# Gram products of a tile in two runs instead of four, and a ninth one-hot table for all tiles

**Profile.** One profiled execution on the slowest core, in us unless ns is written; L12 is line 12 of the kernel. 1 busy time (PEld: TensorE's weight loads), 2 busy tenths in 40 slices (PEclk: granted clock), 3 DMA queues, 4 the chain that ended last, 5 costly groups with the idle time before them and its releaser, 6 DMA issues.

```text
span 107.0 us, 3630 instructions
## 1 busy us (share of the span) xinstructions
PE 100.2 (94%) x1586; PEld 71.0 (66%) x1586; DVE 58.0 (54%) x120; ACT 55.5 (52%) x93; POOL 67.1 (63%) x75
## 2 busy tenths in 40 slices
PE   6799999999999999999998879999999999979992
PEld 6544454545445454546877658999998978867981
DVE  0899999996949497939336910620001510407022
ACT  5574989595956988665748051243421362211230
POOL 3777777787778787777777777777777772000000
DMA  2998868788799344353622122112121212000000
GB/s 84 281 343 317 239 251 211 284 229 323 190 376 263 123 132 168 119 178 58 224 67 54 51 55 55 49 55 72 51 55 49 55 49 55 0 6 6 0 0 0
DMA packets 6867, 13.85 MB, mean 129 GB/s; under 512 B 2369, under 2 KB 3141, under 8 KB 6852
## 3 DMA queue, kind: packets, MB, share of 16 engines
q1 hardware_dynamic: 4596, 9.29, 25.7%
q0 software_dynamic: 2112, 4.33, 14.3%
q10 hardware_dynamic: 144, 0.01, 0.1%
HBM read 13.62 MB, written 0.00 MB: 127 GB/s over the span
## 4 chain that ended last, share of the span: by engine, by line
POOL 60%; issue 20%; PE 12%; DMA 4%; POOLq 1%; ACT 0%; DVE 0%
POOL rows L404 60%; DMA rows<-table,index 3%; PE gram_ps L483 2%; DMA index<-ids 2%; PE feat_ps L539 2%; PE hot_ps L430 1%; POOLq L166 1%; PE gram_ps L559 1%; PE act_ps L532 1%; PE dve_ps L532 1%; PE dve_ps L430 1%; PE act_ps L430 1%; PE act_ps L551 0%; PE feat_ps L471 0%; PE feat_ps L492 0%
## 5 line engine op out<-in xcount | busy, mean ns | idle before, releaser
L404 POOL DMA_INDIRECT rows<-table,index x66 | 66.2, 1003 | 21.2 <-issue 19.8
L639 DVE TENSOR_SCALAR onehot<-ids_row,row_of 128x512 bf16<-128x512 int16 (+1 forms) x67 | 19.4, 360 | 11.1 <-PE hot_ps L462 9.1
L462 PE MATMUL hot_ps<-onehot,table_hot 128*128 128x512 bf16 (+1 forms) x88 | 18.4, 350 | 0.7 <-issue 0.7
L588 ACT ACTIVATE feat<-hot_ps 128x512 f32<-128x512 f32 (+1 forms) x11 | 11.6, 1053 | 14.2 <-PE hot_ps L462 14.2
L462 PE MATMUL hot_ps<-onehot,table_low 128*128 128x512 bf16 (+1 forms) x88 | 18.3, 350 | 0.0
L462 PE MATMUL hot_ps<-onehot,table_rest 128*128 128x512 bf16 (+1 forms) x88 | 18.2, 350 | 0.0
L597 ACT ACTIVATE feat<-feat_ps 128x512 f32<-128x512 f32 (+2 forms) x18 | 11.9, 665 | 7.9 <-PE feat_ps L471 7.9
L483 PE MATMUL gram_ps<-feat 128*32 128x27 f32 x1024 | 13.4, 195 | 2.5 <-issue 2.4
L483 PEld LDWEIGHTS gram_ps<-feat 128*32 128x32 f32 x1024 | 11.3, 110 | 5.5 <-issue 4.6
L578 ACT ACTIVATE distance<-ids_row,minus_row 128x512 f32<-128x512 int16 (+1 forms) x21 | 13.7, 652 | 2.3 <-DMA ids_row<-ids_hot 2.0
L462 PEld LDWEIGHTS hot_ps<-onehot,table_low 128*128 128x128 bf16 x88 | 8.4, 98 | 7.9
(11 more groups left out here) (53 smaller groups left out, 73.9 us busy)
## 6 DMA issues: line engine op xcount, KB each, us to landing
table_hot<-table_padded SPq DMA_DIRECT2D x10, 512.0 KB, 3.9
rows<-table,index POOLq DMA_INDIRECT x66, 3.3
w_pairs<-w_top_by_pair SPq DMA_DIRECT2D x1, 702.0 KB
table_hot<-table_padded SPq DMA_DIRECT2D x2, 256.0 KB, 3.7
ids_row<-ids_hot SPq DMA_DIRECT2D x1, 512.0 KB, 4.8
w_dense<-w_top_by_pair SPq DMA_DIRECT2D x1, 512.0 KB
w_sb<-w_top SPq DMA_DIRECT2D x1, 512.0 KB
ids_row<-ids_hot SPq DMA_DIRECT2D x1, 384.0 KB, 5.1
```

The costliest lines, as they stand in the source:

```text
L404: pool.indirect_dma_start(out=rows[:, row_slot[t] + gathers[t].index(i), :], out_offset=None, in_=tables[i], in_offset=bass.IndirectOffset ...
L462: last = pe.matmul(bank, words[:, D * c:D * (c + 1)], onehot_of(k, c), start=(limb == 0 and c == 0), stop=(limb == LIMBS - 1 and c == SMAL ...
L588: act.activation(feature_slot(1 + len(gathered) + late_first().index(k), FIRST_TILE[k]), by_tile(hot_bank(k)), ACT.Copy).then_inc(hot_copi ...
L639: dve.tensor_scalar(onehot_of(k, c), ids_of(k), row_of[:, c:c + 1], None, ALU.is_equal)\
```

**Old kernel.**

- median of three runs: 110.78 us
- profiled execution's own time: 108.83 us
- its span in the trace: 107.0 us
- granted TensorE clock: 1.00
- TensorE matmul busy: 100.2 us (94%)
- TensorE weight load busy: 71.0 us (66%)
- GpSimd busy: 67.1 us (63%)
- VectorE busy: 58.0 us (54%)
- ScalarE busy: 55.5 us (52%)

**Computes.**

```python
# 26 embedding tables of 128 columns, 512 samples; ids: (512, 26); twelve of the tables have 1000 rows
e = stack([tbl_i[ids[:, i]] for i in range(26)], axis=1)          # (512, 26, 128)
combined = concatenate([dense[:, None, :], e], axis=1)            # (512, 27, 128)
gram = einsum('bfd,bgd->bfg', combined, combined)
z = concatenate([dense, gram[:, iu, ju]], axis=1)                 # 351 pairs
h = concatenate([z, dense], axis=1)                               # (512, 607)
h = maximum(h @ W_top1 + b_top1, 0)                               # 607 x 512
h = maximum(h @ W_top2 + b_top2, 0)                               # 512 x 256
y = h @ W_top3                                                    # 256 x 1
```

**Change tried.** Gram products of a tile stand in two runs of 128 matmuls in place of four of 64. One of the three small tables that were hot for tiles 2 and 3 alone is hot for all tiles, so that tiles 0 and 1 each have one gather less: 64 gathers in place of 66. What stands between the runs in the three lists is regrouped.

```diff
-GRAM_PARTS = 4
+GRAM_PARTS = 2
...
-FIRST_TILE = [0] * 8 + [2] * 3
+FIRST_TILE = [0] * 9 + [2] * 2
...
 PE_ORDER
...
-    ("hot", 7, 0), ("hot", 7, 1), ("hot", 7, 2), ("rows", 1, 2), ("hot", 8, 0),
-
-    ("gram", 0, 0), ("hot", 8, 1), ("gram", 0, 1), ("rows", 1, 3), ("gram", 0, 2), ("hot", 8, 2), ("gram", 0, 3),
-    ("hot", 9, 0), ("rows", 1, 4), ("hot", 9, 1),
-
-    ("gram", 1, 0), ("hot", 9, 2), ("gram", 1, 1), ("rows", 2, 0), ("gram", 1, 2), ("pairs", 0, 0), ("hot", 10, 0),
-    ("gram", 1, 3), ("layer1_open", 0, 0), ("layer1", 0, 0), ("layer1", 0, 1), ("rows", 2, 1), ("pairs", 1, 0), ("hot", 10, 1),
-    ("hot", 10, 2), ("layer2", 0, 0), ("layer2", 0, 1), ("rows", 2, 2), ("rows", 2, 3), ("layer1_open", 1, 0),
-    ("layer1", 1, 0),
-
-    ("gram", 2, 0), ("layer1", 1, 1), ("gram", 2, 1), ("layer2", 1, 0), ("gram", 2, 2), ("rows", 3, 0),
-    ("gram", 2, 3), ("layer2", 1, 1), ("rows", 3, 1), ("layer1_open", 2, 0), ("pairs", 2, 0), ("rows", 3, 2),
-    ("layer1", 2, 0), ("layer1", 2, 1), ("rows", 3, 3), ("layer1_dense", 3, 0), ("layer1_dense", 3, 1),
-    ("layer3_early", 0, 0),
-
-    ("gram", 3, 0), ("gram", 3, 1), ("layer2", 2, 0), ("gram", 3, 2), ("gram", 3, 3), ("layer2", 2, 1),
-    ("layer1_dense", 3, 2), ("layer3", 2, 0), ("pairs", 3, 0), ("layer1_dense", 3, 3), ("pairs", 3, 1),
-    ("layer1_pairs", 3, 0), ("layer1_pairs", 3, 1), ("layer1_pairs", 3, 2), ("layer2", 3, 0), ("layer3", 3, 0),
+    ("hot", 7, 0), ("hot", 7, 1), ("hot", 7, 2), ("rows", 1, 2),
+    ("hot", 8, 0), ("hot", 8, 1), ("hot", 8, 2), ("rows", 1, 3), ("hot", 9, 0),
+
+    ("gram", 0, 0), ("hot", 9, 1), ("hot", 9, 2), ("rows", 1, 4), ("gram", 0, 1), ("hot", 10, 0), ("rows", 2, 0),
+    ("hot", 10, 1),
+
+    ("gram", 1, 0), ("pairs", 0, 0), ("hot", 10, 2), ("layer1_open", 0, 0), ("layer1", 0, 0), ("gram", 1, 1),
+    ("layer1", 0, 1), ("rows", 2, 1), ("pairs", 1, 0), ("layer2", 0, 0), ("layer2", 0, 1), ("rows", 2, 2),
+    ("layer1_open", 1, 0), ("layer1", 1, 0), ("rows", 2, 3),
+
+    ("gram", 2, 0), ("layer1", 1, 1), ("rows", 3, 0), ("gram", 2, 1), ("layer2", 1, 0), ("layer2", 1, 1),
+    ("layer1_open", 2, 0), ("pairs", 2, 0), ("rows", 3, 1), ("layer1", 2, 0), ("layer1", 2, 1), ("rows", 3, 2),
+    ("rows", 3, 3), ("layer3_early", 0, 0),
+
+    ("gram", 3, 0), ("layer1_dense", 3, 0), ("layer1_dense", 3, 1), ("layer2", 2, 0), ("gram", 3, 1), ("layer2", 2, 1), ("layer1_dense", 3, 2), ("layer3", 2, 0),
+    ("pairs", 3, 0), ("layer1_dense", 3, 3), ("pairs", 3, 1), ("layer1_pairs", 3, 0), ("layer1_pairs", 3, 1),
+    ("layer1_pairs", 3, 2), ("layer2", 3, 0), ("layer3", 3, 0),
```

More of the change, by code:

```diff
@@ L132 @@
     ("hot", 5, 0), ("rows", 1, 0), ("onehots", 7, 0), ("hot", 6, 0), ("rows", 1, 1), ("onehots", 8, 0),
-    ("hot", 7, 0), ("rows", 1, 2), ("onehots", 9, 0), ("rows", 1, 3), ("hot", 8, 0), ("onehots", 10, 0),
-    ("rows", 1, 4), ("hot", 9, 0), ("rows", 2, 0), ("pairs", 0, 0), ("layer1", 0, 0),
-    ("rows", 2, 1), ("pairs", 1, 0), ("hot", 10, 0), ("layer2", 0, 0), ("rows", 2, 2),
[2 rows of a table removed]
+    ("hot", 7, 0), ("rows", 1, 2), ("onehots", 9, 0),
+    ("hot", 8, 0), ("rows", 1, 3), ("onehots", 10, 0), ("rows", 1, 4), ("hot", 9, 0), ("rows", 2, 0), ("pairs", 0, 0),
+    ("hot", 10, 0), ("layer1", 0, 0), ("rows", 2, 1), ("pairs", 1, 0), ("layer2", 0, 0), ("rows", 2, 2),
[2 rows of a table added]
     ("pairs", 3, 0), ("pairs", 3, 1), ("layer1", 3, 0), ("layer2", 3, 0),
@@ L144 @@
     ("onehots", 6, 0), ("split", 6, 0), ("onehots", 7, 0), ("split", 7, 0), ("w1_sum", 0, 0), ("onehots", 8, 0),
[L145 to L148, removed]
+    ("split", 8, 0), ("onehots", 9, 0), ("split", 9, 0), ("onehots", 10, 0),
+    ("split", 10, 0), ("square", 0, 0), ("square", 1, 0),
+    ("layer1", 0, 0), ("layer2", 0, 1), ("layer1", 1, 0), ("square", 2, 0), ("layer1", 2, 0), ("layer3_early", 0, 0),
+    ("square", 3, 0), ("square", 3, 1), ("layer3", 2, 0), ("layer1", 3, 0), ("layer2", 3, 1), ("layer3", 3, 0),
 ]
```

**Estimate beforehand.** It took TensorE to bound the kernel nearly throughout, gathers almost as tightly. Plain work nets near 0, stalls grow from 1.7 to about 3 us, waits add 0.3, gathers save 0.24: about +1.2 us, 111.9 us, range 109.7 to 113.7.

**Outcome.** The kernel now needs 2.4% more time.

The changed kernel takes 112.41 us, median of four runs (111.92 to 114.37), against 110.77 us for the kernel before (110.24 to 110.9) beside it. The ratio is 1.0245, with a 95% interval of 1.0176 to 1.0313: slower, clear of noise, though whether by more than 2% the interval leaves open. The ratio is larger than that of the two medians, 1.015, because it is formed from fast executions alone, and the fastest of the kernel before, the profiled one with 108.83 us, sets which of its executions count as fast. In two later series of 13 executions each, the kernel before had medians of 110.68 and 110.77 us and never took less than 109.18 us. The profiled execution of after took 111.92 us, its span 110.1 us against 107.0 us; these 3.1 us therefore overstate the usual change.

The account below looks back on a forecast made before the run.

Parts of the forecast that it names:

- The added one-hot work: On TensorE, three more limbs at 512 instead of 256 columns add 2.5 us; two transposes fewer return 0.2 us.
- The longer Gram runs: On TensorE, merging Gram runs of 64 into 128 saves 0.4 us at each of six merges ahead of tile 3, 2.4 us.
- The price of 10 ns for a matmul: In Gram runs on TensorE: 128 matmuls took 1.27 us, 10 ns each, against 13 ns in a run of 48.
- The stalls for instructions: TensorE stalls called issue, recurring inside Gram runs; those ahead of tile 3 should grow from 1.7 us to about 3 us.
- the second run of tile 1: A Gram run where little else shares its instruction block, so up to 2.5 us is lost.
- The 3.9 us: On TensorE, a block of 126 or 127 matmuls, each with a weight load, seems to come no faster than this.
- The shorter distances between stages: Between layers, layer2 to the next tile's layer1_open, shorter distances add some 0.3 us of waits.
- The wait that was named: Between layer2 and the next tile's layer1_open, where shorter distance was to add some 0.3 us of waits.
- The gathers: TensorE waits only 0.24 us for the last gather, at 90.98 us; earlier gathers save that 0.24 us.

**Why the prediction was right, and where its sum was not.**

It forecast a slower kernel, 111.9 us; 112.41 was measured. The main cause of the slowdown is the ninth one-hot table for all tiles: 2.3 us more matmuls on a TensorE that was already busy for 94% of the span. The runs show it: the regrouping without that table measured 0.9967 of the kernel before (0.9915 to 1.0018), and the table without the regrouping 1.0146 (1.0061 to 1.0231).

The forecast told it another way. By its sum the table and the longer Gram runs cancel, and what decides is the stalls called issue, idle time of TensorE that it put down to instructions arriving late. It saw them grow; they shrank, and the Gram runs gave nothing back. That the total came out near is luck: several terms were off in opposite directions.

- **The added one-hot work, 2.5 us less 0.2 us for the transposes of the two gathers left out: right.** Three limbs took 5.18 us at 512 columns against 2.6 at 256, and with that table taken back to half the span fell from 110.1 to 107.4 us.
- **The longer Gram runs, 2.4 us back: wrong, and the largest miss.** The price of 10 ns for a matmul was read from the one run of 128 in the trace before, 1.27 us, in tile 3, where all gathers had landed. In the other tiles gathers run beside each long run, and it took 1.52 to 1.89 us. The six runs of 128 come to 10.63 us from start to next instruction; the twelve runs of 64 had come to 9.9 us, stalls left out. With the gathers of tiles 2 and 3 left out, the six runs took 1.21 to 1.44 us, 7.84 us in all, so it is the gathers that slow them. How they do it was not tested.
- **The stalls for instructions, 1.3 us more: wrong in sign.** The forecast took a block of about 126 matmuls with their weight loads to come no faster than every 3.9 us, and named the second run of tile 1 as a place that would lose time. The place was right: TensorE stood still for 0.97 us right behind that run, in the middle of a group of six matmuls of one layer. The count holds too: from there to the stall inside the last Gram run lie 631 matmuls, five times 126. The Trainium skill, "Runtime: NRT & Kernel Launch", section "Instruction fetch mechanics", has instructions refilled in blocks of 256; the 126 matmuls and as many weight loads agree. It also calls the cost of crossing a block mostly hidden; the stalls of 0.2 to 1.5 us in these traces do not agree. That late blocks are the cause is argued from this count and the place of the stalls; no run changed the blocks alone. The size failed: all such stalls ahead of tile 3 fell from 1.66 to 0.97 us and did not grow to 3. The 3.9 us are no lower bound, since the block ahead of the stall in the last Gram run, counted back 126 matmuls through the run of 128 ahead of it, lasted an estimated 3.1 us in the trace before and 3.3 us after. Nor is a stall of one size: at one place it took 0.97 us in the changed kernel and 0.44 us with an unchanged list ahead of it.
- **The shorter distances between stages, 0.3 us: too small, and in the wrong place.** The wait that was named, of a tile's first layer for the second layer of the tile ahead, cost 0.24 us, as thought. Missed was that the last transposes of tiles 2 and 3 now stand nearly or directly ahead of the Gram products that need ScalarE's copy of them: 1.04 and 0.47 us. With the old order around these two places put back, both waits were gone, and the span was 108.6 us in place of 110.1. Whether the second is a lasting gain is open, since the stall in the last Gram run was 1.14 us there and 0.55 us in the changed kernel.
- **The gathers, 0.24 us: too small.** With two gathers less and nothing else changed, the kernel before measured 0.9835 (0.9773 to 0.9897), some 1.8 us. The step that failed was to read their worth from one wait in one trace, and that trace was the quickest execution of the kernel (108.83 us against a median of 110.77). Where the 1.8 us go is not settled: a second trace of the kernel before, at 109.97 us, shows 0.38 us of waiting for gathers.

In the two spans, the terms now read: one-hot work 2.35, waits for copies 1.51, the layer 0.24, stalls for instructions 0.69 less ahead of tile 3 and 0.19 less in it, the wait for the last gather 0.24 less. That is 3.0 of the measured 3.1 us, so in these two traces the merging of the runs is worth about nothing. The small terms are not firm: a second trace of the kernel before spans 108.2 us in place of 107.0. Between the medians the change is only 1.64 us, because the median of the kernel before is 1.9 us over its profiled execution, and that of the changed kernel 0.5 us.

**What to carry to other kernels.**

Where two engines are nearly even, count work moved from one to the other in full on the second: here two gathers less were worth 1.8 us, and the matmuls that replaced them cost 2.3 us, with new waits beside them. Take the price of an instruction from rows in the stage where it will run; a run of 128 small matmuls was 1.2 us to the next instruction behind the last gather and 1.5 to 1.9 us beside gathers. Trust no stall or wait of half a microsecond from one trace, and no price taken from the quickest execution. When a list is regrouped, look for each consumer whose producer's copy used to be hidden behind a stage that now stands elsewhere.

**What was not expected of the hardware.**

- Gathers slow a stream of small matmuls that shares no data with them: 128 Gram matmuls took 1.52 to 1.89 us with two gathers beside them and 1.21 to 1.44 us without, at a granted clock of 1.00 and with 39 to 69 GB/s moved. Within one run, 40 matmuls were under way in a stretch of 0.15 us with 246 GB/s moved, and 11 in one with nothing moved, as a gather started on GpSimd.
- TensorE stands still at places 126 matmuls, or a multiple of that, apart, inside groups of matmuls with no wait between them: 631 matmuls lie between two such stalls of the changed kernel, 252 where the late gathers were left out. In that last trace the Gram runs were 2.8 us shorter and the stalls 1.1 us longer; that the one follows from the other is not shown.
- The same kernel at a granted clock of 1.00 had spans of 107.0 and 108.2 us, and the stall in its last Gram run was 0.74 us in one trace and 1.27 in the other.
